# Another order of the first pair's roundings, sums, additions and turn in an adjacency product with normalisation

**Profile.** One profiled execution on the slowest core, in us unless ns is written; L12 is line 12 of the kernel. 1 busy time (PEld: TensorE's weight loads), 2 busy tenths in 40 slices (PEclk: granted clock), 3 DMA queues, 4 the chain that ended last, 5 costly groups with the idle time before them and its releaser, 6 DMA issues.

```text
span 393.5 us, 6771 instructions
## 1 busy us (share of the span) xinstructions
PE 379.3 (96%) x2457; PEld 342.5 (87%) x2457; DVE 314.0 (80%) x514; ACT 171.7 (44%) x254; POOL 120.3 (31%) x162
## 2 busy tenths in 40 slices
PE   7999999999999999999999997999999999999994
PEld 6777887888888888888888896999999999999994
DVE  1777879887764889986874799998989898989744
ACT  1655445533325355534324433545463636354620
POOL 1155655632214334523114210404040404040301
PEclk9999999999999999999999999999999999999998
DMA  7999875467373886778878594868696868664001
GB/s 221 343 345 346 237 203 178 141 203 243 111 213 108 255 278 216 220 251 263 261 232 215 154 234 150 220 208 214 204 225 197 213 203 214 196 182 140 28 27 55
DMA packets 69010, 80.15 MB, mean 204 GB/s; under 512 B 6257, under 2 KB 55281, under 8 KB 68977
## 3 DMA queue, kind: packets, MB, share of 16 engines
q1 hardware_dynamic: 65664, 67.66, 59.4%
q10 hardware_dynamic: 3312, 12.06, 8.8%
HBM read 58.72 MB, written 20.97 MB: 203 GB/s over the span
## 4 chain that ended last, share of the span: by engine, by line
PE 87%; DVE 6%; issue 3%; DMA 2%; ACT 1%; SPq 1%; POOLq 0%; POOL 0%; DVEq 0%; ACTq 0%
PE ps L572 26%; PE ps L574 26%; PE ps L573 26%; PE ps L608 4%; PE ps L616 3%; DMA store<-adj 1%; PE ps L578 1%; DVE s L1104 1%; DMA a<-turned_rows 1%; DVE s_r L1111 1%; ACT ring L846 1%; DVE lots_s L920 1%; PE ps L589 1%; DVE turned_late L1016 1%; PE ps L599 0%
## 5 line engine op out<-in xcount | busy, mean ns | idle before, releaser
L572 PE MATMUL ps<-store_lo,ring 128*128 128x256 f32 x328 | 93.0, 283 | 2.1 <-DVE xy L1124 2.1
L573 PE MATMUL ps<-store_lo,ring 128*128 128x256 f32 x328 | 92.8, 283 | 0.0
L572 PE MATMUL ps<-u_hi,w_hi 128*128 128x512 f32 x176 | 69.7, 396 | 0.0
L573 PE MATMUL ps<-u_lo,w_hi 128*128 128x512 f32 x176 | 68.5, 389 | 0.0
L574 PE MATMUL ps<-u_hi,store_lo 128*128 128x512 f32 x176 | 68.5, 389 | 0.0
L572 PEld LDWEIGHTS ps<-store_lo,ring 128*128 128x128 f32 x328 | 62.9, 192 | 2.5 <-DVE a_lo_r L1111 1.6
L573 PEld LDWEIGHTS ps<-store_lo,ring 128*128 128x128 f32 x328 | 63.0, 192 | 0.0
L1016 DVE STREAM_TRANSPOSE turned<-strips 128x512 f32<-128x512 f32 x52 | 52.1, 1081 | 12.6 <-DMA strips<-adj 12.6
L846 ACT ACTIVATE ring<-a 128x1024 fp32r<-128x1024 f32 x32 | 33.9, 1059 | 44.5 <-PE ps L574 31.3
L559 POOL TENSOR_SCALAR minus_mean<-mean_var 128x1 f32<-128x1 f32 x14 | 15.5, 1108 | 109.0 <-DVE mean_var L1134 109.0
L574 PE MATMUL ps<-store_lo,s_r 128*128 128x256 f32 x152 | 43.0, 283 | 0.0
(11 more groups left out here) (129 smaller groups left out, 823.8 us busy)
## 6 DMA issues: line engine op xcount, KB each, us to landing
a<-turned_rows SPq DMA_DIRECT2D x128, 128.0 KB, 3.3
strips<-adj SPq DMA_DIRECT2D x104, 128.0 KB, 3.5
turned_rows<-turned ACTq DMA_DIRECT2D x23, 512.0 KB, 3.4
u_x<-x SPq DMA_DIRECT2D x16, 256.0 KB, 4.3
xy<-x SPq DMA_DIRECT2D x16, 256.0 KB, 2.9
out<-xy SPq DMA_DIRECT2D x16, 256.0 KB, 3.6
lots_s<-adj SPq DMA_DIRECT2D x13, 256.0 KB, 4.2
strips_late<-adj SPq DMA_DIRECT2D x24, 128.0 KB, 3.3
```

Of the source, the lines that this page charges most:

```text
L572: nc.tensor.matmul(out_, hi, mov_hi, start=first, stop=False, skip_group_check=onto)
L573: nc.tensor.matmul(out_, hi, mov_lo, start=False, stop=False, skip_group_check=onto)
```

**Starting point.**

| | us |
|---|---|
| time, median of 3 runs | 395.65 (395.25 to 396.04) |
| the profiled execution's own time | 395.25 |
| its span in the trace | 393.5 |
| TensorE (PE) busy | 379.3, 96% |
| VectorE (DVE) busy | 314.0, 80% |
| ScalarE (ACT) busy | 171.7, 44% |
| GpSimd (POOL) busy | 120.3, 31% |

**Computes.**

```python
def adjacent_mat(adj):
    adj = adj + eye(n)
    deg = sum(adj, axis=1)
    dinv = where(deg > 0, deg ** -0.5, 0)
    return dinv[:, None] * adj * dinv[None, :]

def reference(x, adj):            # x (2048, 512), adj (2048, 2048), float32
    a = adjacent_mat((adj + adj.T) * 0.5)
    y = (adj @ a) @ x
    return layernorm(x + y, axis=-1, eps=1e-5)
```

**Patch.** Only the first pair is touched. ScalarE rounds s1 and s2 (products 3 and 2) ahead of a12 (product 1), all three before the last panel's end; before, s2 and s1 came after the last panel's `z_bot`. VectorE takes low part 3 and the sum s4 ahead of its wait for the last panel, low part 2 ahead of the low part of z, low parts 4 to 6 and the first late turn ahead of the fourth product's addition, and the next pair's s1 behind that. The waits count by the new order (`nth_high`, `nth_low`). The operations themselves are the same.

```diff
+        FIRST_HIGH = [0, 3, 2, 1]
+        FIRST_LOWS = [0, 3, 1, 2]
+
+        def nth_high(j):
+            return FIRST_HIGH.index(j) if j < RING else j
+
+        def nth_low(j):
+            return max(FIRST_LOWS.index(m) for m in range(j + 1)) if j < RING else j
...
-                pe.wait_ge(s_lo2, j + 1)
+                pe.wait_ge(s_lo2, nth_low(j) + 1)
...
             side_high(0)
+            side_high(3)
+            side_high(2)
             side_high(1)
             act.wait_ge(s_mm, len(REST))
             z_made(HK - 1, NB - 1 - G, z_bot, s_zb)
             act.wait_ge(s_zb, HK)
             z_high(HK - 1, B21, 2, blocks(z_bot, 2))
-            side_high(2)
-            side_high(3)
...
-                    dve.wait_ge(s_hi2, j + 1)
+                    dve.wait_ge(s_hi2, nth_high(j) + 1)
...
             side_low(0)
             side_sum(0, 1)
+            side_low(3)
+            side_sum(0, 2)
             dve.wait_ge(s_mm, len(REST))
             side_low(1)
+            side_low(2)
             dve.wait_ge(s_zh, 4 * HK - 1)
             z_low(HK - 1, B21, 2, blocks(z_bot, 2))
-            side_sum(0, 2)
-            side_low(2)
             add_product(0, 0)
+            side_sum(0, 3)
             dve.wait_ge(s_zh, 4 * HK)
             z_low(HK - 1, T2, 3, z_part(HK - 1, T2, 3, 1, False))
-            side_low(3)
-            side_sum(0, 3)
             add_product(0, 1)
+            side_low(4)
+            side_low(5)
             add_product(0, 2)
+            side_low(6)
+            turn_some(1)
+            add_product(0, 3)
+            side_sum(1, 0)
             for i in range(PAIRS):
                 for s in range(7):
-                    if 7 * i + s >= 3:
+                    if 7 * i + s >= 4:
                         add_product(i, s)
-                    if s == 3 and turns:
+                    if s == 3 and i > 0 and turns:
                         turn_some(1)
-                    if 1 <= s <= 4 and i + 1 < PAIRS:
+                    if 1 <= s <= 4 and i + 1 < PAIRS and (i, s) != (0, 1):
                         side_sum(i + 1, s - 1)
                     if s >= 5:
                         statistics(2 * i + s - 5)
-                    side_low(7 * i + s + RING)
+                    if 7 * i + s >= 3:
+                        side_low(7 * i + s + RING)
```

**Forecast.** The prediction took VectorE to bound the first pair, with only its idle time to be won: the fifth addition 2.65 us earlier moves everything behind it, 395.65 - 2.65 = 393.0 us, range 392.3 to 394.4.

**Outcome.** New time over old: 0.9941, so faster.

The changed kernel took 393.28 us (median of 4 executions, 392.47 to 394.75), against 395.77 us for the kernel before on the same chip: 0.9941 of it, 95% interval 0.9924 to 0.9957. The change makes the kernel faster; by how much differs from execution to execution, and a part of the reason is in the trace. One of the later timing's twelve executions, at 399.7 us, was in a slower state of the chip and is left out of all that is said here (with it the median would be 394.58 us).

What follows compares the result with a forecast made beforehand.

Steps and rivals of the forecast that it cites:

- VectorE bounds the first pair: First pair: TensorE stands idle three times, 3.7 us in all, each time until a VectorE addition has freed an accumulator.
- two of TensorE's three gaps close: First pair: the first two gaps (0.73, 1.55 us) close; about 1.4 to 1.7 us stays before the seventh product.
- the seventh product's start hangs on the fifth addition: First pair: the seventh product waits for the fifth product's addition, at 243.26 us before; the end moves by as much.
- the fifth addition comes at 240.6 us: First pair: next pair's a12 lands at 238.37, then s4 and a low part, 1.13 us each; 2.65 us earlier than 243.26.
- the turn, taken some 5 us earlier: Strongest way to a slower end: store and loads delay next pair's a12 by 3.5 us, giving 396.5 us; slower: chance 0.05.
- the sequence is the old one, moved as a whole: From the seventh product to the kernel's end: everything moves 2.65 us earlier, 395.65 to 393.0 us.

Runs made afterwards that it cites:

- later timing: The changed kernel, unaltered, timed again against the kernel before on the same chip: 394.38 us, 0.9965 (0.9945 to 0.9985).

**Why the prediction came out as it did.**

The main cause of the faster time is that VectorE, which set the pace of the first pair, no longer stands idle for 2.46 us until the first pair's a12 has landed and been rounded. From the first pair's s1 to the fifth addition it took 26.5 us before and 24.5 and 24.3 us in two traces of the changed kernel, with the same instructions. TensorE came to the seventh product 2.35 us sooner after the first one in both of these traces (19.19 us against 21.54). The early part of the new order (s1 and s2 rounded ahead of a12, and what VectorE takes ahead of the first addition) is what removes that idle time: alone it made the kernel 1.0 us faster. The later part (low parts 4 to 6, the turn and the next pair's s1 taken earlier) alone made it 2.1 us slower; there the idle time stays and the third and fourth additions stand behind more work, but the size of that loss isn't wholly explained. Together they bring the seventh product sooner than the early part alone (19.19 us against 20.17), because the sum s3 and the low parts fill the waits (1.18 and 0.28 us) in which the early part alone gives time back. That the times are better too isn't shown: the early part alone took 394.56 us with no fall of the clock in its trace, the whole change 393.28 and 394.38 us in two timings, with a fall in both traces.

- That VectorE bounds the first pair, and that two of TensorE's three gaps close: right. Three waits (3.7 us) became one of 1.76 us; 1.4 to 1.7 had been forecast, though the prediction's own figures, 3.7 less 2.65, leave only 1.0. Waits fell by 1.9 us and the start of the seventh product by 2.35, so each of the two that closed cost an estimated 0.2 us beyond the idle time shown.
- That the seventh product's start hangs on the fifth addition: right. With that addition alone taken two instructions earlier the wait vanished and the kernel took 392.4 us.
- That the fifth addition comes at 240.6 us, held by the landing of the next pair's a12: right in size, half right in cause. It came at 241.28 and at 240.82. In the second trace VectorE waited 0.42 us for that a12; in the first it came 1.1 us after the landing, since the first pair's a12 had landed later and VectorE had still lost 0.84 us there. Transfer and VectorE arrive almost together, and either may be last.
- That the turn, taken some 5 us earlier, could let out a store and loads that delay the next pair's quarters enough to lose it all: not seen. With the turn put back alone the time was 394.67 us beside 394.38, and a12 landed at 237.9 and 238.6 us in the changed kernel, against 238.4 before.
- The step that failed: that from the seventh product on "the sequence is the old one, moved as a whole", so that the kernel's end would gain the whole 2.65 us. The seventh product started 1.98 us earlier in one trace and 2.44 in the other, but in both the granted clock of TensorE fell to 0.50 (1.2 GHz) during that product, which lasted 4.44 us instead of 2.94. 1.50 us were given back, and the last matmul came only 0.49 and 0.95 us earlier (387.27 and 386.81 against 387.76): 1.98 - 1.50 and 2.44 - 1.50, within 0.01. (1.98 and 2.44 differ because the first pair's first product began at 222.65 us in the one trace and 222.19 in the other, against 222.28 before.) The Trainium skill, "TensorE: Matmul & The Clock Gate", Part 1, says that the gate that follows TensorE's activity grants two levels, half and full, 1.2 and 2.4 GHz; the rows agree, with 0.50 and 1.00 and values between only in stretches that hold a change.

So the 393.0 us forecast was right in the mechanism on VectorE and lucky in the number: its gain was too large (2.35 us instead of 2.65), it left the clock out, and the first timing seems to have held few executions with a fall. Of the 15 executions in the two timings nine, with a mean granted clock of 0.996 or more, have a median of 393.2 us, and the six others one of 395.2. That a fall behind the wait makes this whole difference isn't shown. Traced are 1.50 us of the 2.0; the mean also counts the end of the span, after the last matmul, where the clock was at 0.50 in the trace of the first timing; and three of the nine, at 0.999 or 1.000, took 394.0 to 394.8 us. The first timing, 393.28 us, had three of the former kind in four; the second, 394.38, six in eleven, and it lies at the very top of the forecast range (394.4).

**What to carry to other kernels.**

Where an engine that works in program order sets the pace, list its idle times and ask of each which ready instruction from further down could stand there; but then follow the order on to the next wait, for time won early is given back at the first place that has nothing to fill it. The instruction that frees a buffer for the bottleneck engine belongs ahead of long preparations for later work: one addition moved by two places closed the wait that was left. And where several short waits become one longer one, look at the clock behind it: here it fell behind such a wait in three traces, which cost 1.5 us each time, and held in a fourth.

**What the runs showed of the hardware that was not expected.**

TensorE's clock fell though the engine had shown no idle time since the second product's start at 222 to 223 us, apart from one wait. It fell behind waits of 1.76, 1.76 and 2.46 us, and it held behind waits of 1.92 and 2.15 us in two other traces, each with a shorter wait ahead (0.27 us in the one, three of 0.29 to 1.04 us in the other), and behind 1.55 and 1.39 us before, so the length of the wait alone doesn't decide, and what does is open here.

Some of VectorE's operations take longer while GpSimd works. This is the timeline of GpSimd in the kernel after, making differences of z:

```profile
224.00 1.27 POOL L532 TENSOR_TENSOR store<-z_bot,z_top 128x256 f32<-128x256 f32 x1 [10.53 <-ACT z_bot L808]
225.35 1.60 POOL L532 TENSOR_TENSOR store<-store,z_top 128x256 f32<-128x256 f32 x1
227.03 1.07 POOL L532 TENSOR_TENSOR store<-z_bot,store 128x256 f32<-128x256 f32 x1
```

Beside them the low part of s2 took 1.76 us, against 1.22 for the same operation otherwise. The Trainium skill, "SBUF — State Buffer", section "SBUF: two separate sides", says that a VectorE operation with two SBUF inputs and a GpSimd operation that reads SBUF exclude each other, whichever starts first holding up the other. The extra 0.54 us agrees, and so does the operation ahead of it: begun at 223.45, before the first difference, it took its usual 1.23 us. That one waits for the whole of the other, these rows don't show. In the kernel before, two of VectorE's operations of that size fell into the stretch (1.77 and 1.75 us); after, one, and the sum s3 with 1.42 us.
